# V as a float16 pair and three half-width products in the attention of a fused block

### What does this kernel compute?

```python
def _causal_attention(Q, K, V):
    scores = jnp.einsum('bhqd,bhkd->bhqk', Q, K) / jnp.sqrt(D)
    scores = jnp.where(causal, scores, -inf)
    return jnp.einsum('bhqk,bhkd->bhqd', softmax(scores), V)

xn = _layernorm(x)
fused = jnp.einsum('btc,fc->btf', xn, W_attn)     # Q, K, V for 16 heads
...
out = _causal_attention(Qf, Kf, V)                # (1, 16, 4096, 32)
attn = jnp.einsum('btc,oc->bto', out, W_proj)
...
return x + attn + ffn(xn)
```

### What was edited?

V is stored as a float16 pair in place of three bfloat16 parts. A key block has four groups of 32 columns: high part, ones, low part, zeros. A product uses 64 stationary columns, (high, ones) or (low, zeros). For each pair of key blocks there are three products: high probabilities with (high, ones), high probabilities with (low, zeros), low probabilities with (high, ones), all three added in the same 64 rows of PSUM. The first block of the pair goes to rows 0 to 63, the second to rows 64 to 127, thus to the two column halves of the array. All six matmuls stand together behind the scores and the search matmuls of their slot, and the low probabilities are waited for before the third product only. For the first query tile the upper 64 rows are first written by a matmul with zeros. At the end two groups of rows are added in place of three, and the sums of the two halves are added before they are inverted.

```diff
-        v_parts = sb("v_parts", [P, 2, H, 4, D], BF16)
+        v_rows = sb("v_rows", [P, 2, H, 4, D], F16)
...
                     act.wait_ge(v_saved[b % 2], t * (TB // 2 * 16) + (b // 2 + 1) * 16)
-                    nc.scalar.activation(v_parts[:, b % 2, :, 0, :], by_head(acc[b % 2][:, :]),
-                                         ACT.Copy, scale=factor[:, 1:2]).then_inc(high_ready, 1)
-                    act.wait_ge(v_left, t * TB + (b + 1))
-                    nc.scalar.activation(v_parts[:, b % 2, :, 1, :], by_head(v_rest[:, b % 2, :]),
-                                         ACT.Copy).then_inc(v_mid, 1)
+                    nc.scalar.activation(v_rows[:, b % 2, :, 0, :], by_head(acc[b % 2][:, :]),
+                                         ACT.Copy, scale=V_SCALE).then_inc(v_high, 1)
...
-                    dve.wait_ge(high_ready, t * (NQK + TB) + (NQK + b + 1))
-                    nc.vector.scalar_tensor_tensor(out=by_head(v_rest[:, b % 2, :]),
-                                                   in0=by_head(acc[b % 2][:, :]),
-                                                   scalar=factor[:, 1:2],
-                                                   in1=v_parts[:, b % 2, :, 0, :],
-                                                   op0=ALU.mult, op1=ALU.subtract)\
-                        .then_inc(v_left, 1)
+                    dve.wait_ge(v_high, t * TB + (b + 1))
+                    nc.vector.scalar_tensor_tensor(out=v_rows[:, b % 2, :, 2, :], in0=by_head(acc[b % 2][:, :]),
+                                                   scalar=V_SCALE, in1=v_rows[:, b % 2, :, 0, :],
+                                                   op0=ALU.mult, op1=ALU.subtract).then_inc(v_ready, 1)
                     if not last and not first:
                         normalise(t + 1, b)
-                    dve.wait_ge(v_mid, t * TB + (b + 1))
-                    nc.vector.tensor_tensor(v_parts[:, b % 2, :, 2, :], by_head(v_rest[:, b % 2, :]),
-                                            v_parts[:, b % 2, :, 1, :], ALU.subtract)\
-                        .then_inc(v_low, 1)
...
-        v_sb = [sb(f"v_sb{k}", [P, NB, P], BF16) for k in (0, 1)]
+        v_sb = [sb(f"v_sb{k}", [P, NB, 4 * D], F16) for k in (0, 1)]
+        zeros = sb("zeros", [P, 2 * D], F16)
...
-            def product_step(it, n, x, last=False):
+            def product_step(it, n, last=False):
 
                 head, k = divmod(n, NPAIR)
                 s = head % 2
                 i, steps = PAIRS[k]
-                tile = head * NT + i
-                j, q0, col, width, _ = steps[x]
-                if x == 0:
-                    if k == 0:
-                        pe.wait_ge(v_loaded[s], it * 16 + (head // 2 + 1) * 16)
-                    if j == 0:
-
-                        pe.wait_ge(out_copied, it * (2 * NT) + (tile + 1))
-                    pe.wait_ge(low_pool, it * NIT + (n + 1))
-                    if width_of(n) > split_of(n, last):
-                        pe.wait_ge(low_dve, it * NDVE + (dve_before(n, last) + 1))
-                for part in (0, 1):
-                    rhs = (probs_high[:, n % NP_BUF, col:col + width, 1] if part == 0
-                           else probs_low[:, n % NP_BUF, col:col + width])
-                    mm = nc.tensor.matmul(out_ps[tile % 2][:, q0:QT], v_sb[s][:, j, :], rhs,
-                                          start=(j == 0 and part == 0),
-                                          stop=(j == TB * (i + 1) - 1 and part == 1))
-                if x == len(steps) - 1:
-                    mm.then_inc(pv_done, 1)
+                tile, first_pair, last_pair = head * NT + i, steps[0][0] == 0, steps[1][0] == TB * (i + 1) - 1
+                bank = out_ps[tile % 2]
+                if k == 0:
+                    pe.wait_ge(v_loaded[s], it * 16 + (head // 2 + 1) * 16)
+                if first_pair:
+                    pe.wait_ge(out_copied, it * (2 * NT) + (tile + 1))
+                pe.wait_ge(exp_done, it * (2 * NIT) + (2 * n + 2))
+                if i == 0 and first_pair:
+                    nc.tensor.matmul(bank[2 * D:P, :], zeros[:, :], probs_high[:, n % NP_BUF, 0:QT, 1],
+                                     start=True, stop=False)
+                for part, at in ((0, 0), (0, 2 * D), (1, 0)):
+                    if part == 1:
+                        pe.wait_ge(low_pool, it * NIT + (n + 1))
+                        if width_of(n) > split_of(n, last):
+                            pe.wait_ge(low_dve, it * NDVE + (dve_before(n, last) + 1))
+                    for x, (j, q0, col, width, _) in enumerate(steps):
+                        rhs = (probs_high[:, n % NP_BUF, col:col + width, 1] if part == 0
+                               else probs_low[:, n % NP_BUF, col:col + width])
+                        mm = nc.tensor.matmul(bank[2 * D * x:2 * D * (x + 1), q0:QT],
+                                              v_sb[s][:, j, at:at + 2 * D], rhs,
+                                              start=(first_pair and part == 0 and at == 0
+                                                     and not (i == 0 and x == 1)),
+                                              stop=(last_pair and part == 1))
+                mm.then_inc(pv_done, 1)
 
             def slot(it, n, last=False):
 
@@ -1128,8 +1123,8 @@
                         score_step(it, n + 1, x)
                     for c, diff in halves[cuts[x]:cuts[x + 1]]:
                         (pe_search_diff if diff else pe_search)(pe, base, 1 - head, c)
-                    if x < 2 and n >= PV_LAG:
-                        product_step(it, n - PV_LAG, x, last)
+                if n >= PV_LAG:
+                    product_step(it, n - PV_LAG, last)
...
-                nc.vector.tensor_tensor(part[:, 0, :], part[:, 0, :], part[:, 2, :], ALU.add)\
-                    .then_inc(out_step, 1)
-                dve.wait_ge(out_step, u + 1)
                 if u >= 2:
                     dve.wait_ge(attn_low, u - 1)
-                nc.vector.scalar_tensor_tensor(out=attn[:, u % 2, :], in0=part[:, 0, :],
-                                               scalar=keep["v_scale"][:, 0:1], in1=part[:, 3, :],
-                                               op0=ALU.mult, op1=ALU.mult).then_inc(attn_ready, 1)
+                nc.vector.tensor_tensor(attn[:, u % 2, :], part[:, 0, :], part[:, 3, :], ALU.mult)\
+                    .then_inc(attn_ready, 1)
...
-                        late = late_sums[0:2 * LATE_SPREAD, i % 2, :]
-                        dve.wait_ge(sums_in, 16 * (i + 2))
-                        nc.vector.reciprocal(late, late).then_inc(sums_inverted, 1)
+                        late = late_sums[0:2 * LATE_SPREAD, i % 2, :, :]
+                        dve.wait_ge(sums_in, 32 * (i + 2))
+                        nc.vector.tensor_tensor(late[:, 0, :], late[:, 0, :], late[:, 1, :], ALU.add)\
+                            .then_inc(sums_added, 1)
+                        dve.wait_ge(sums_added, i + 2)
+                        nc.vector.reciprocal(late[:, 0, :], late[:, 0, :]).then_inc(sums_inverted, 1)
...
-                    sp.dma_start(parts[:, u % RING, 0:3, :],
-                                 scratch["out"][0:3, c * P:(c + 1) * P, i * QT:(i + 1) * QT]
-                                 .rearrange("k r q -> r k q")).then_inc(parts_in[u % RING], 16)
+                    sp.dma_start(parts[:, u % RING, 0:2, :],
+                                 scratch["out"].rearrange("(x k) r q -> x k r q", k=2)
+                                 [:, 0, c * P:(c + 1) * P, i * QT:(i + 1) * QT]
+                                 .rearrange("x r q -> r x q")).then_inc(parts_in[u % RING], 16)
...
-        "v": nc.dram_tensor("v_scratch", (T, H, P), BF16).ap(),
...
+        "v": nc.dram_tensor("v_scratch", (T, H, 4 * D), F16).ap(),
```

More of the change, by code:

```diff
@@ L47 @@
 FP8_SLACK = 1.0625
+V_SCALE = FUSE_TOP / (C * W_TOP * XN_SCALE)
 NQK = 2 * CC
@@ L70, in token_phase @@
         kd_part = sb("kd_part", [P, 2, 2, QT // 2], F16)
-        v_rest = sb("v_rest", [P, 2, C], F32)
-        ffn_out = v_rest
+        ffn_out = sb("ffn_out", [P, 2, C], F32)
         gate = sb("gate", [P, 2, QT], F32)
@@ L131, in token_phase @@
         qk_low = sem("qk_low")
-        v_left = sem("v_left")
-        v_mid = sem("v_mid")
-        v_low = sem("v_low")
+        v_high = sem("v_high")
+        v_ready = sem("v_ready")
         qk_saved = [sem("qk_saved0"), sem("qk_saved1")]
@@ L191, in _ @@
                 for b in range(TB):
-                    sp.wait_ge(v_low, t * TB + (b + 1))
+                    sp.wait_ge(v_ready, t * TB + (b + 1))
                     sp.dma_start(scratch["v"][bass.ds(t * QT + b * P, P), :, :],
-                                 v_parts[:, b % 2, :, :, :].rearrange("p h k d -> p h (k d)"))\
+                                 v_rows[:, b % 2, :, :, :].rearrange("p h k d -> p h (k d)"))\
                         .then_inc(v_saved[b % 2], 16)
@@ L223, in _ @@
```

(59 more changed lines are left out.)

### Where does the old version spend its time?

The page is one execution under the profiler, slowest core; times in us unless marked ns, Lnnn a source line. Parts: engine busy times, 40 slices in busy tenths (PEclk is TensorE's granted clock), DMA queues, the critical chain, the costliest instruction groups (busy, mean ns, idle before and its releaser), DMA issues.

```text
span 3279.2 us, 62192 instructions
## 1 busy us (share of the span) xinstructions
PE 2923.6 (89%) x14736; PEld 1361.9 (42%) x14736; DVE 2325.6 (71%) x5560; ACT 2030.0 (62%) x3998; POOL 1497.7 (46%) x1369
## 2 busy tenths in 40 slices
PE   4899999999689989999998998999999898996776
PEld 1344444444234444444444444444444444442322
DVE  6643333443578879788897887988889788896664
ACT  4432222233368778777787877878778787785332
POOL 1111111011046556655565655666566565565452
PEclk9999999999789999999999999999999999998788
DMA  7111110111401120211202112021120202203553
GB/s 257 61 58 58 58 54 26 42 51 58 87 14 33 36 55 15 57 33 36 55 14 58 29 40 55 14 58 26 44 55 14 58 23 46 57 16 98 162 157 131
DMA packets 154728, 188.42 MB, mean 57 GB/s; under 512 B 75182, under 2 KB 99758, under 8 KB 151310
## 3 DMA queue, kind: packets, MB, share of 16 engines
q1 hardware_dynamic: 149470, 171.60, 19.1%
q10 hardware_dynamic: 4912, 12.87, 1.2%
HBM read 104.36 MB, written 79.95 MB: 56 GB/s over the span
## 4 chain that ended last, share of the span: by engine, by line
PE 50%; issue 11%; DVE 4%; DMA 3%; ACT 3%; POOL 2%; SPq 1%; DVEq 1%; ACTq 0%; POOLq 0%
PE out_ps L1113 23%; PE scores L1086 10%; PE search L932 6%; PE search L944 5%; DMA kd_sb<-kd_scratch 2%; ACT probs L1271 2%; POOL probs_low L1047 1%; PE search L949 1%; PE search L1161 1%; DVE probs_low L1201 1%; ACT excess L963 1%; PE search L951 1%; DVE row_max L979 1%; PE scores L1090 1%; DVE row_max L975 1%
## 5 line engine op out<-in xcount | busy, mean ns | idle before, releaser
L1047 POOL TENSOR_TENSOR probs_low<-probs 128x544 f16<-128x544 f32 (+14 forms) x1152 | 1318.6, 1153 | 915.4 <-ACT probs L1271 691.0
L1271 ACT ACTIVATE probs<-scores 128x512 f32<-128x512 f32 (+3 forms) x2304 | 1291.2, 574 | 400.8 <-PE scores L1086 287.4
L1201 DVE TENSOR_TENSOR probs_low<-probs 128x608 f16<-128x608 f32 (+5 forms) x1144 | 1113.5, 978 | 124.2 <-ACT probs L1271 85.5
L1113 PE MATMUL out_ps<-probs,v_sb 128*128 128x512 bf16 (+3 forms) x2304 | 868.3, 377 | 74.0 <-POOL probs_low L1047 46.8
L1086 PE MATMUL scores<-q_sb,k_sb 97*128 97x512 f16 (+3 forms) x2304 | 847.9, 369 | 34.7 <-issue 30.9
L1113 PE MATMUL out_ps<-probs_low,v_sb 128*128 128x512 f16 (+3 forms) x2304 | 843.7, 366 | 0.0
L975 DVE CUSTOM_DVE_ANT_0 excess<-excess,search 128x384 f32<-128x384 f32 (+3 forms) x1117 | 655.2, 592 | 105.8 <-PE search L944 61.2
L963 ACT ACTIVATE excess<-search 128x128 f32<-128x128 f32 (+2 forms) x1115 | 598.0, 537 | 106.1 <-PE search L932 90.6
L932 PE MATMUL search<-kd_sb,q_sb 96*128 96x128 f16 (+2 forms) x1115 | 390.6, 350 | 106.7 <-DMA kd_sb<-kd_scratch 60.0
L944 PE MATMUL search<-k_sb,q_sb 96*128 96x384 f16 (+3 forms) x1117 | 389.2, 348 | 8.6 <-ACT excess L963 3.6
L1113 PEld LDWEIGHTS out_ps<-probs,v_sb 128*128 128x128 bf16 x2304 | 227.5, 99 | 295.5 <-POOL probs_low L1047 61.9
(11 more groups left out here) (142 smaller groups left out, 2200.8 us busy)
## 6 DMA issues: line engine op xcount, KB each, us to landing
out_scratch<-out_sb SPq DMA_DIRECT2D x120, 256.0 KB
parts<-out_scratch SPq DMA_DIRECT2D x32, 768.0 KB
qk_scratch<-qk_part SPq DMA_DIRECT2D x128, 128.0 KB, 2.0
v_scratch<-v_parts SPq DMA_DIRECT2D x32, 512.0 KB, 2.6
v_sb<-v_scratch SPq DMA_DIRECT2D x16, 1024.0 KB, 11.5
q_sb<-qk_scratch SPq DMA_DIRECT2D x48, 256.0 KB, 4.4
k_sb<-qk_scratch SPq DMA_DIRECT2D x48, 256.0 KB, 6.2
x_sb<-in_x SPq DMA_DIRECT2D x8, 1024.0 KB, 14.7
```

The costliest lines, as they stand in the source:

```text
L1047: nc.gpsimd.tensor_tensor(probs_low[:, n % NP_BUF, 0:width], probs[:, n % NP_BUF, 0:width], probs_high[:, n % NP_BUF, 0:width, 1], ALU.sub ...
L1113: mm = nc.tensor.matmul(out_ps[tile % 2][:, q0:QT], v_sb[s][:, j, :], rhs, start=(j == 0 and part == 0), stop=(j == TB * (i + 1) - 1 and p ...
L1201: nc.vector.tensor_tensor(probs_low[:, n % NP_BUF, split:total], probs[:, n % NP_BUF, split:total], probs_high[:, n % NP_BUF, split:total, 1],
L1271: nc.scalar.activation(probs[:, n % NP_BUF, col:col + width], scores[m % BANKS][:, 0:width], ACT.Exp, scale=EXP_SCALE).then_inc(exp_done, 1)
```

### What were the times without the change?

| | |
|---|---|
| time, median of 2 runs | 3277.67 us (3275.29 to 3280.05) |
| span of the profiled execution | 3279.2 us |
| mean granted TensorE clock | 0.958 |
| TensorE busy | 2923.6 us (89%), 14736 matmuls |
| VectorE busy | 2325.6 us (71%) |
| ScalarE busy | 2030.0 us (62%) |
| GpSimd busy | 1497.7 us (46%) |
| DMA | 188.42 MB, mean 57 GB/s |

### What did the forecast say?

The prediction took TensorE as the nearest limit in the attention phase and summed 3278 - 211 (overlap) + 50 (width changes) + 30 (VectorE and ScalarE) - 5 (tail) = 3142 us. Its range was 3040 to 3400 us.

### Did it help?

New time over old: 1.0214, so slower.

The changed kernel takes 3348.91 us (3346.95 to 3350.88), 71 us more than 3277.67; the ratio is 1.0214, with a 95% interval from 1.0184 to 1.0243. The prediction was 3142 us.

A forecast was written before the change was run, and what follows sets the result against it.

The forecast's parts named there:

- TensorE is the nearest limit in the attention: Attention phase, about 720 to 3200 us: TensorE is busy 278 of 300 us, VectorE 252, ScalarE 240.
- The two halves run side by side, and this takes 211 us by columns: Attention products on TensorE: only the wider block of each pair counts, 718 us after about 929, so 211 us less.
- Changes between full and half width cost 0.02 us each, 50 us in all, 95 at most: TensorE, two changes for each of 1,152 pairs of key blocks: 50 us likely, about 95 as an upper guess.
- The strongest case against the forecast: TensorE: every change of width empties the array, 0.17 us twice for 1,152 pairs, 392 us, giving 3459 us; no own chance.
- The order does no harm; the later wait for the low part gives slack: Attention products: the third product alone now waits for the low part, which gives some slack; no size given.
- VectorE and ScalarE near their limit take 30 us: Attention slots: VectorE and ScalarE come close to the limit once a slot is a tenth shorter, costing 30 us.
- The tail returns 5 us, since GpSimd waits less for smaller transfers: Tail: GpSimd waits 88.5 us for transfers made a quarter smaller; 5 us back, against one more addition per set of sums.

### Why was the prediction wrong?

The prediction was 3142 us; the kernel took 3349 us, 71 us more than before. The main cause is the place of the product matmuls in TensorE's order: full-width products, grouped and put last in the slot as the change does, took 3323 us by themselves, 44 of the 71 us. The other 26 us are the half width, because its changes of width ate the overlap. (A slot is TensorE's work for one pair of key blocks: scores, a share of the search, and the products of an earlier pair.)

The forecast was 207 us too low. By the terms of its sum, 157 of them are the price of the changes of width, 46 the slower pairs and 44 the order, for which it had no term. Against that, 30 us for the other engines did not show and the tail gave 21 more than forecast; 11 us are left over. The time lies inside the stated range of 3040 to 3400 us, which had room for dear changes of width; no part of it came from the order.

- *TensorE is the nearest limit in the attention.* Right: three full-width matmuls in place of the six, at the same place and with half of the products left out, took 157 us less than the six.

- *The two halves run side by side, and this takes 211 us by columns.* The overlap is right. Two half-width matmuls of 512 columns start within 0.004 us of each other, but a pair takes 0.24 us (0.251 for the first of the three and 0.226 for the second), where the sum had 0.22; over these two pairs in each of 1,152 slots that is some 46 us. The third pair's surplus belongs to the step out.

- *Changes between full and half width cost 0.02 us each, 50 us in all, 95 at most.* This is the term that failed most, by 157 us. The trace shows 0.31 us from a full-width matmul of 512 columns to the first half-width one, and 0.31 us from the last pair to the next full-width matmul, where 0.22 is usual: 0.09 us each, 1,152 × 0.18 = 207 us. With the products in two places, thus four changes a slot, the kernel took 3460 us in one run against 3274. The strongest case against the forecast, a loss at every change of width, named the right cost at twice its price (0.17 us); that the array is emptied, as it said, is not shown. What the trace shows is that at such a step the stationary columns are loaded with their own matmul and not, as elsewhere, during the one before; that load takes 0.10 us.

The starts of the matmuls, as medians over 1000 to 2860 us, show what a pair of key blocks costs TensorE, the group and what its entry takes beyond the stream:

| queries of the pair's two blocks | before, us | after, us | a head |
|---|---|---|---|
| 512 and 512 | 0.884 + 0.005 | 0.790 + 0.096 | x56 |
| 512 and 384 | 0.775 + 0.005 | 0.788 + 0.096 | x8 |
| 256 and 128 | 0.337 + 0.005 | 0.455 + 0.096 | x8 |

(The left column is measured on the kernel with four grouped full-width products; its full group is within 0.002 us of twice the 0.443 us that the kernel before takes for each of its two groups.) Full pairs break even to 0.003 us. The pairs at the diagonal lose 0.10 and 0.21 us, for the wider block sets the time of both halves while the price of entering and leaving stays. Sum: 8 × 0.104 + 8 × 0.209 - 56 × 0.003 = 2.3 us a head, 37 us for 16, where the three terms above give 207 + 46 - 211 = 42. A short group of this kind in the changed kernel's timeline, of 256 and 128 queries:

```profile
1899.97 0.38 PE L933 MATMUL search<-k_sb,q_sb 96*128 96x512 f16 x1
1900.28 0.41 PE L1107 MATMUL out_ps<-probs,v_sb 128*64 128x256 bf16 x4
1900.42 0.38 PE L1107 MATMUL out_ps<-probs_low,v_sb 128*64 128x128 f16 x2
1900.73 0.39 PE L1076 MATMUL scores<-q_sb,k_sb 97*128 97x512 f16 x1
```

At an equal place half width made a head 3.5 to 3.7 us longer; 1.2 to 1.4 us of that stay unexplained. Between 1000 and 2860 us the granted clock was 0.96 for half width and 0.97 for full width at either place. One per cent of a head's 138 to 143 us is 1.4 us, an estimate that would cover it. But the width isn't shown to be the reason of the lower clock: with half of the full-width products left out it was 0.96 too.

- *The order does no harm; the later wait for the low part gives slack.* The second step that failed. The prediction looked at the wait that the change relaxed and not at the matmuls that it pushed together, and the sum had no term for them. With the products last, both scores and all search matmuls of a slot stand together. A search matmul needs a PSUM bank that the third search matmul before it filled. In these waits ScalarE must have read it, and ScalarE's own queue has the exponentials before it. Engines and their waits in the changed kernel's timeline (in brackets the idle time and its releaser):

```profile
1902.47 1.15 ACT L1267 ACTIVATE probs<-scores 128x512 f32<-128x512 f32 x2
1902.51 0.38 PE L921 MATMUL search<-kd_sb,q_sb 96*128 96x512 f16 x1
...
1903.30 0.39 PE L921 MATMUL search<-kd_sb,q_sb 96*128 96x512 f16 x1
1903.43 0.69 ACT L952 ACTIVATE excess<-search 128x512 f32<-128x512 f32 x1
...
1904.17 0.39 PE L933 MATMUL search<-k_sb,q_sb 96*128 96x512 f16 x1 [0.47 <-ACT excess L952]
1904.38 0.71 ACT L952 ACTIVATE excess<-search 128x512 f32<-128x512 f32 x1
1904.49 0.64 PE L1107 MATMUL out_ps<-probs,v_sb 128*64 128x512 bf16 x4
```

The output of the search matmul of 1902.51 us is read by ScalarE from 1903.43 to 1904.12, after two exponentials, and until then its bank is taken; TensorE idles 0.47 us before 1904.17. The products that could have filled them stand behind the waiting matmul. Such waits add up to 3.6 us in the kernel before, 80.7 in the changed one, 83.8 with the order alone, 5.4 and 5.8 with the products moved ahead of the last third of the search matmuls. That move took 75 us off, 3349 to 3274, with nothing else changed. On the relaxed wait alone the prediction may well be right: four full-width products, grouped and with the same relaxed wait, but ahead of the last third of the search matmuls, took 3248 us, some 30 less than the kernel before. Whether the grouping or the wait gives them was not tried.

- *VectorE and ScalarE near their limit take 30 us.* Not in this kernel, which got no faster. Where TensorE was really relieved, far more than 30 us was lost. Three full-width matmuls in place of four save the 211 us of the column count without any change of width; the time fell by 131 us with the products last in the slot (3323 to 3192) and by 89 with them further ahead (3248 to 3159), some 26 of each in the tail, which these runs had shorter with the new form of V. In the heads the search matmuls then wait for the other engines, for ScalarE (76.4 us) in the first of them and for VectorE (48.2 us) in the second; what share of the loss is theirs was not separated. So with free changes of width too the changed kernel would have stayed above 3142 us: the run that stands for this took 3192.

- *The tail returns 5 us, since GpSimd waits less for smaller transfers.* Too small, and hardly by that wait: from the last turning of the maxima to the end the time fell from 312 to 286 us, but GpSimd's wait in the last 219 us went from 88.5 to 85.9 only.

```profile
POOL parts L1051 <- DMA parts<-inverse_scratch: 85.9, 21, 18.7
```

The runs with the float16 V and two groups of rows to be added have this gain whether their products are half-width (283 to 286 us) or full-width (283 and 284 us, with half of the products left out); those with the bfloat16 V don't (310 us at either place). So it goes with the data's form and not with the columns; which of the smaller transfers, the lacking addition or the lighter load of VectorE gives it was not tried.

- *All at once, with the signs:* fifteen heads at +3.1 us for the order and +3.5 for the width make 98 us, the tail gives back 26: 72, for 71 measured.

### What carries over to other kernels?

Two column halves of the array overlap almost wholly, but each passage between full-width and half-width matmuls cost 0.09 us here, so count the passages first: with a group of three overlapped pairs between full-width neighbours it broke even where both blocks had 512 columns and lost where the blocks were narrower or of unequal width. In an in-order engine the order is part of the cost: here it paid to put matmuls whose data were ready in front of those that waited for a bank, and a change that regroups them should be timed once with the regrouping alone. Here that would have shown the 44 us of the new place, and one step on, that grouped full-width products ahead of the last search matmuls beat the kernel before by 1%.

### What did the runs show of the hardware?

- Matmuls of 64 stationary columns with outputs in rows 0 to 63 and 64 to 127 of one PSUM bank run at the same time: median distance of their starts 0.004 us, 0.24 us for the pair at 512 columns. The Trainium skill, TensorE: Matmul & The Clock Gate, Measured speedup vs the span model, gives about 4 ns for each further tile; the trace agrees on the starts, and has besides the pair's 0.24 us, which are 0.02 more than a single matmul's place.
- A passage between full and half width cost 0.09 us in either direction by the starts, and 0.08 by the run with twice as many of them.
- Between matmuls of one width the next stationary columns were loaded from the start of the matmul before, 0.22 us ahead of their own (median of the kernel before over 1000 to 2860 us, 512 columns); at a passage the load of 0.10 us started within 0.01 us of its own matmul (median of the kernel with the six products moved forward).
